# The two arms of a branch on VectorE, exchanged

### What does this kernel compute?

```python
def _top_p_attention(X, W1, W2, W3):
    q = X @ W1.T @ W2.T
    k = X @ W3.T
    logits = q @ k.T / TAU
    probs = jax.nn.softmax(logits, axis=-1)
    idx = jnp.argsort(-probs, axis=-1)
    sp = jnp.take_along_axis(probs, idx, axis=-1)
    cs = jnp.cumsum(sp, axis=-1)
    keep_sorted = cs - sp < TOP_P
    rows = jnp.arange(probs.shape[0])[:, None]
    mask = jnp.zeros(probs.shape, dtype=bool).at[rows, idx].set(keep_sorted)
    A = probs * mask
    return A / jnp.maximum(A.sum(-1, keepdims=True), 1e-12)
...
for n in range(STEPS):
    A = _top_p_attention(Xa, W1, W2, W3)
    Xf = R @ Xf
    Xa = A @ Xa
    Z = Z + Xf @ U1[n].T + Xa @ U2[n].T
```

### What does the change do?

The condition is turned round and the two arms change places. What each arm computes, and when, stays the same.

```diff
                     border_value(G)
                     open_rows = any_row()
-                    with v.If(open_rows != 0):
-                        settle(G, [exps_of(T) for T in here])
-                    with v.Else():
+                    with v.If(open_rows == 0):
                         keep(here[0])
                         keep(here[1])
+                    with v.Else():
+                        settle(G, [exps_of(T) for T in here])
                     if g + 2 < NP:
                         squares(G + 2)
```

### Where does the old version spend its time?

One profiled execution on the slowest core, in us unless ns is written; L12 is line 12 of the kernel. 1 busy time (PEld: TensorE's weight loads), 2 busy tenths in 40 slices (PEclk: granted clock), 3 DMA queues, 4 the chain that ended last, 5 costly groups with the idle time before them and its releaser, 6 DMA issues.

```text
span 2575.8 us, 44043 instructions
## 1 busy us (share of the span) xinstructions
PE 2045.4 (79%) x15407; PEld 1790.3 (70%) x15407; DVE 2011.0 (78%) x3784; ACT 1853.4 (72%) x2917; POOL 776.0 (30%) x1525
## 2 busy tenths in 40 slices
PE   3659999999998996178877887788488792899998
PEld 1338888878877894067766776677377791888888
DVE  3498888798879831688788878888987734999996
ACT  3578788887888733999988788788488621666665
POOL 0124333353335301333433442543234301111110
PEclk9679999999999997589989899899789895999999
DMA  2102222222222232012333243233233336445451
GB/s 57 41 19 90 90 90 95 92 91 87 93 94 75 93 121 79 2 52 69 65 77 74 75 79 77 73 77 76 38 77 75 95 95 199 173 182 201 174 191 62
DMA packets 73984, 235.88 MB, mean 92 GB/s; under 512 B 11377, under 2 KB 52209, under 8 KB 53233
## 3 DMA queue, kind: packets, MB, share of 16 engines
q1 hardware_dynamic: 72560, 231.61, 30.1%
q10 hardware_dynamic: 1152, 1.05, 0.2%
HBM read 220.30 MB, written 12.34 MB: 90 GB/s over the span
## 4 chain that ended last, share of the span: by engine, by line
PE 42%; ACT 20%; DVE 13%; issue 10%; DMA 6%; DVEq 4%; ACTq 4%; POOL 1%; POOLq 0%; SPq 0%
PE ps_lg L1461 5%; PE ps_tp L1507 5%; PE ps_a L1532 5%; ACT unread L752 4%; PE ps_a L1517 4%; PE ps_r L1658 4%; PE ps_a L1658 4%; PE ps_r L1517 4%; PE ps_r L1532 4%; DMA adj_ring<-in_adjt 3%; ACT e_ring L719 3%; PE ps_lg L1647 3%; DVE cand L1137 2%; ACT at_ring L824 2%; DVE e_ring L1055 2%
## 5 line engine op out<-in xcount | busy, mean ns | idle before, releaser
L824 ACT COPY at_ring<-ps_tp 128x512 f32<-128x512 f32 x512 | 288.8, 578 | 290.2 <-PE ps_tp L1507 285.6
L1461 PE MATMUL ps_lg<-k_t,q_cur 64*128 64x512 f32 x1024 | 291.9, 693 | 188.3 <-DVE e_ring L1055 173.8
L752 ACT ACTIVATE unread<-e_ring,minus,rate 128x4096 uint8<-128x4096 f32 x108 | 410.6, 3802 | 5.0 <-issue 0.6
L1507 PE MATMUL ps_tp<-ident,e_ring 128*128 128x128 f32 x1728 | 281.7, 289 | 112.6 <-ACT at_ring L824 112.3
L1055 DVE TENSOR_SCALAR_CACHE_REDUCE e_ring<-ps_lg 128x2048 f32<-128x2048 f32 x108 | 247.5, 2291 | 121.1 <-PE ps_lg L1461 114.9
L1137 DVE MAX8 cand<-w_buf 128x8 f32<-128x256 f32 x1024 | 340.1, 410 | 0.1
L1507 PEld LDWEIGHTS ps_tp<-ident,e_ring 128*128 128x128 f32 x1728 | 208.6, 148 | 181.8 <-ACT at_ring L824 136.1
L1461 PEld LDWEIGHTS ps_lg<-k_t,q_cur 64*128 64x128 f32 x1024 | 98.4, 206 | 293.7 <-DVE e_ring L1055 177.7
L541 POOL TENSOR_SCALAR tgt<-zrow 128x1 f32<-128x1 f32 x64 | 124.2, 1941 | 576.7 <-ACT e_ring L719 449.5
L1130 DVE SCALAR_TENSOR_TENSOR w_buf<-e_ring,hi 128x4096 f32<-128x4096 f32 x54 | 242.2, 4485 | 59.4 <-ACT hi L815 53.8
L1256 DVE SCALAR_TENSOR_TENSOR e_ring<-e_ring,vst 128x4096 f32<-128x4096 f32 x49 | 217.9, 4483 | 89.9 <-issue 89.9
(11 more groups left out here) (360 smaller groups left out, 4833.7 us busy)
## 6 DMA issues: line engine op xcount, KB each, us to landing
adj_ring<-in_adjt SPq DMA_DIRECT2D x128, 1024.0 KB, 5.3
e_ring<-in_adj SPq DMA_DIRECT2D x16, 2048.0 KB, 7.7
adj_ring<-in_adj SPq DMA_DIRECT2D x16, 2048.0 KB, 7.6
q_cur<-q_scratch SPq DMA_DIRECT2D x64, 64.0 KB, 2.3
z_scratch<-z_out SPq DMA_DIRECT2D x16, 128.0 KB, 1.7
k_t<-z_scratch SPq DMA_DIRECT2D x16, 128.0 KB, 2.1
k_t<-in_x SPq DMA_DIRECT2D x16, 128.0 KB, 2.3
x_scratch<-k_t SPq DMA_DIRECT2D x16, 128.0 KB, 6.8
```

The lines of the kernel that those rows point to most:

```text
L752: sc.activation(unread[:], exps_of(T), (ACT.Relu, ACT.Sign)[kind], bias=minus1[:], scale=rate[:, k:k + 1], accum_out=sums[:, k, kind:kind ...
L824: sc.copy(at_ring[:, i % 4, :], ps_tp[:, use % 2, :]).then_inc(tp_out, 1)
L1461: mm = t_.matmul(ps_lg[:, u, 512 * c:512 * c + 512], q_cur[rows, g % 2, P * j:P * j + P], k_t[rows, col:col + 512], start=True, stop=True)
L1507: mm = t_.transpose(bank[:, P * i:P * i + P], exps_of(T)[:, P * blk:P * blk + P], ident[:])
```

### How fast was the old version?

| | before |
|---|---|
| median of three runs | 2570.0 us |
| profiled execution, its own time | 2577.59 us |
| its span | 2575.8 us |
| TensorE matmul busy | 2045.4 us (79%) |
| VectorE busy | 2011.0 us (78%) |
| ScalarE busy | 1853.4 us (72%) |
| mean granted TensorE clock | 0.909 of full speed |
| masking passes of `keep` (L1256) | 56, in 28 pairs |
| masking passes of `settle` (L1200) | 8, in 4 pairs |

### What did the forecast say?

The chain of waits was taken to set the end: +9 us for open pairs and -2 us for one masked pair, +7 us; with 6 to 13 us gained on near paths, about -3 us: 2567 us, between 2548 and 2581 us.

### Did it help?

The edit hardly moved the run time (-0.18%).

With the arms exchanged the kernel took 2566.7 us (median of 19 runs, 2562.3 to 2570.6), against 2570.5 us for the kernel before (19 runs, 2566.6 to 2578.2). The ratio is 0.9982 with a 95% interval of [0.9975, 0.9989]: about 4.6 us less, between 2.8 and 6.4 us. So it is faster, and by less than 0.3%. A ratio is not always that of the two medians, so both are given throughout.

The account below looks back on a forecast made before the run.

Parts of the forecast that it names:

- The size of the gap: VectorE's idle time before the masks: a taken jump costs about 2.3 us over falling through, 64 us over 28 masked pairs.
- The cost handed to the four pairs with open rows: Before the marks, now reached by the jump: 4 x 2.3 = 9 us more, all four pairs on the chain.
- The long jump at the end of the masking arm: Masking arm's end: a jump over the long search is now needed; two passes of 4.48 us should hide most of it.
- One gap of 28 on the path: Before the masks: the chain of waits passes through one of 28 masked pairs, at 148 us, worth -2 us.
- Six to thirteen microseconds from the other gaps: First pairs and second step: a tenth to a fifth of VectorE's freed 64 us, 6 to 13 us, reaches the end.
- The middle of the first step absorbs: There PE is busy 569 of 610 us, VectorE 514; a shorter VectorE gap mostly becomes a longer wait elsewhere.

### Why was the prediction right, and where two of its terms were wrong?

The forecast was 2567 us, between 2548 and 2581 us, with "within 0.3%" the likeliest; 2566.7 us were measured, 0.18% less than before. The total was right. Two of its terms were wrong and cancelled, so that it came this close was luck.

**The main cause.** The exchange took 67.5 us of idle time from VectorE, and 4.6 us reached the end. The one piece that can be named is the gap of the very first pair, which became 2.8 us shorter (3.87 to 1.07 us): in three kernels with that pair exchanged the way to the next reading of the flag took 47.3 us, in the three with it as before 50.1 or 50.2 us. There TensorE stood waiting for VectorE, 25.0 us. With every pair but the first exchanged, 64.7 us of idle time went and the time was that of before (ratio 1.0000 [0.9990, 1.0010]). So the gain hangs on the first pair; that its 2.8 us arrive at the end is likely but not shown by itself, as the first pair alone gave 1.8 us, from 4.4 us faster to 0.8 us slower. The rest was turned into other waits of VectorE: for logits from 114.9 to 148.9 us, for ScalarE's level from 54.3 to 63.9 us, for TensorE's sums from 31.7 to 39.5 us.

**The size of the gap: right in sum.** The step was that the taken jump costs 2.3 us more than falling through, 64 us over 28 pairs. Measured: 67.5 us. But it is not one price. The 28 gaps before were of two kinds, 12 of 1.2 to 1.5 us and 16 of 3.5 to 6.6 us, and with the arm that the jump passes over cut from some 115 to some 23 instructions all 28 were between 0.9 and 1.6 us. In each of the 16 long gaps, and in none of the 12 short ones, the trace shows a packet of VectorE's instructions being fetched, and the masks start 1.3 to 1.5 us behind its end. So the cost lies in whether the target of the jump must be fetched first, which hangs on how far the jump goes and where it lands. The fetches were not saved by the exchange (150 packets before, 149 after): 17 more of them now fall into the masking passes, 52 in place of 35, where they delay nothing.

**The cost handed to the four pairs with open rows: wrong.** The step was 4 x 2.3 = 9 us more, all on the path. That they are on the path was right: in a kernel where one such pair's wait happened to be 3.84 us shorter, the next reading of the flag came 3.2 us sooner. But the wait ahead of the marks only went from 3.5 to 4.0 us in all. The jump to them passes over two masking passes and one further jump, and adds 0.1 us a pair to what falling through had taken. The wait at the end of the arm became shorter and others inside it longer; from the flag to the first instruction behind the arm the four pairs took 134.4 us in all before and after. In place of +9 us stands 0.0 us. The prediction had priced the jump by its being taken, when the same distance that made the one jump dear makes the other cheap.

**The long jump at the end of the masking arm: right.** It now passes over the search, in 28 pairs, and the passes of 4.48 us hide it: in all 28 the next instruction starts with no wait behind the masks. One new wait of 2.6 us ahead of a later pass (L1130), for which the profile names no releaser, ends 0.03 us after ScalarE has finished the level that this pass reads, so it is a wait for ScalarE.

**One gap of 28 on the path: right as far as the runs resolve.** Of the masked pairs, the chain of waits passed through the one at 148 us alone; it was priced at -2 us and gave -2.8 us up to the next reading of the flag.

**Six to thirteen microseconds from the other gaps: not found.** The step was that the chain is only one of several near paths, so that a tenth to a fifth of the 64 us would come through. With all pairs but the first exchanged, the ratio of 1.0000 leaves room for 2.6 us at most; with the second step alone it is 1.0003 [0.9991, 1.0016]. The term was too large, by about as much as the term for the open pairs. One of these gaps shows how the time goes: in the last pair of the first step 3.9 us of a gap shortened by 4.9 us reached the next reading, and 3.3 us of them were gone again by the reading after that.

**The middle of the first step absorbs: right.** In one of its pairs the gap shrank by 5.82 us and a wait of 5.68 us for logits appeared within the pair.

**Summed again.** By what was measured: -2.8 us for the first pair and 0.0 us for the open ones, so -2.8 us, where the medians differ by 3.8 us and the ratio gives 4.6 us less (2.8 to 6.4 us). Between 0 and 3.6 us of the gain have no named source.

**Open.** Exchanging the pairs of the first step alone gave 5.4 us (2.3 to 8.2; the medians are 2.7 us apart), the first pair alone 1.8 us (from 4.4 us faster to 0.8 us slower). Whether other pairs of the first step add a microsecond or two is not settled by these intervals.

### What carries over to other kernels?

Lay the arm that is taken often directly behind the branch, and above all ask how many instructions each jump passes over: here the jump over the two masking passes left a gap of 0.9 to 1.3 us, where falling through had left 0.8 to 1.1 us; the jump over some 115 instructions left 3.5 to 6.6 us in 16 of 28 places, and no gap where two passes of 4.48 us were in work while it was made. Before counting on the idle time that this frees, look at who waits for whom right behind the gap: if the engine that consumes the result stood waiting there, the time reaches at least the next stage; if it has its own order and its own load, the gap only moves. And a total can be right through two wrong terms, so read single terms in the trace, interval by interval, where the total is too small to tell them apart.

### What did the runs show of the hardware?

A taken jump has no one price. In the order of before, the idle time between reading the flag and the masks was 1.2 to 1.5 us in 12 pairs and 3.5 to 6.6 us in 16, for the same code at different places of the program. It belongs to the place: the second and third pair showed 1.25 and 4.40 us before, 1.27 and 4.76 us with the first pair alone exchanged, and 1.25 and 5.03 us with the second step alone exchanged. Over some 23 instructions in place of some 115 it was never above 1.6 us.

The long gaps are fetches of instructions. One queue of the profile moved fewer packets when the searches were left out of VectorE's program (110 in place of 150), while the other instruction queue stayed at 122. A packet of 8192 bytes of that queue lies inside each of the 16 long gaps and inside none of the 12 short ones, and the masks start 1.3 to 1.5 us behind its end. It starts 1.7 to 4.8 us after the flag is there; why it starts later in some gaps of the first step is open.

The Trainium skill, page "Runtime: NRT & Kernel Launch", section "Instruction fetch mechanics", says that the instruction memory of most engines holds two blocks of 16 KiB, 256 instructions each, and that a taken branch to a target outside of them waits for a fetch. The trace agrees with the wait for a fetch: there are two kinds of gap, by place, each of the long kind holds a packet, and the short distance shows none of the long kind. The block's size does not agree for VectorE: its packets here are of 8192 bytes (1.22 MB in 150), and the measurement decides. The other instruction queue moved 2.00 MB in 122 packets, 16.4 KB each, which is the size that the page states. Which jumps left the two blocks was not worked out.
